# Layer norm statistics of an attention stage moved from VectorE to ScalarE and GpSimd, and the key spreads divided over two units

**Profile.** One profiled execution on the slowest core, in us unless ns is written; L12 is line 12 of the kernel. 1 busy time (PEld: TensorE's weight loads), 2 busy tenths in 40 slices (PEclk: granted clock), 3 DMA queues, 4 the chain that ended last, 5 costly groups with the idle time before them and its releaser, 6 DMA issues. The chain is left out here.

```text
span 490.2 us, 21950 instructions
## 1 busy us (share of the span) xinstructions
PE 445.0 (91%) x7770; PEld 330.8 (67%) x7771; DVE 407.7 (83%) x1426; ACT 284.4 (58%) x823; POOL 337.3 (69%) x460
## 2 busy tenths in 40 slices
PE   3899999999999999999999997859899999999980
PEld 2355656556566666656656564549899999999980
DVE  5499999999999999999999999745788877777671
ACT  3567667666766666666676675216555555555650
POOL 2434577788787787778878875633887887666673
PEclk9999999999999999999999999869999999999996
DMA  6634333433433433343343342455789988888800
GB/s 202 179 69 92 74 84 80 115 85 88 96 92 85 101 94 89 83 112 82 89 103 88 84 97 66 119 149 157 211 229 256 268 252 217 232 234 216 242 38 0
DMA packets 85470, 64.36 MB, mean 131 GB/s; under 512 B 41506, under 2 KB 73060, under 8 KB 85376
## 3 DMA queue, kind: packets, MB, share of 16 engines
q1 hardware_dynamic: 68736, 28.45, 24.9%
q10 hardware_dynamic: 12288, 26.05, 19.8%
q0 software_dynamic: 4352, 8.60, 4.9%
HBM read 49.18 MB, written 14.34 MB: 130 GB/s over the span
## 5 line engine op out<-in xcount | busy, mean ns | idle before, releaser
L972 ACT ACTIVATE hidT<-S,w_tile 128x128 f32<-128x128 f32 x284 | 81.2, 369 | 59.3 <-PE S L471 59.3
L947 ACT ACTIVATE k_own<-k_pad,cf_sb 128x256 f32<-128x256 f32 x256 | 108.7, 503 | 2.4 <-POOL k_pad L1055 2.3
L938 ACT ACTIVATE prob_t<-T 128x512 f32<-128x512 f32 x128 | 69.7, 595 | 51.3 <-PE T L396 51.2
L1115 POOL DMA_INDIRECT out<-done_rows,token_i x71 | 72.0, 1014 | 22.2 <-issue 19.0
L571 DVE TENSOR_REDUCE neg_max<-S 128x16 f32<-128x1024 f32 x64 | 77.6, 1212 | 3.0 <-PE S L386 3.0
L481 PE MATMUL T<-w_sb,hidT 128*128 x568 | 77.3, 279 | 1.0 <-ACT hidT L972 0.7
L577 DVE TENSOR_TENSOR below_max<-S,neg_max 128x1024 f32<-128x1024 f32 x64 | 77.8, 1215 | 0.1
L1082 POOL DMA_INDIRECT routed_rows<-row,place_i x64 | 69.0, 1078 | 11.5 <-issue 10.9
L471 PE MATMUL S<-rowsT,w_tile 128*128 128x128 f32 x568 | 76.8, 278 | 0.0
L1068 POOL TENSOR_TENSOR rstd<-veps,cf_sb 128x1 f32<-128x1 f32 x64 | 36.3, 568 | 56.9 <-DVE veps L611 56.7
L386 PE MATMUL S<-k_own,qT 64*32 64x512 f32 x1024 | 71.4, 615 | 0.0
(11 more groups left out here) (120 smaller groups left out, 705.9 us busy)
## 6 DMA issues: line engine op xcount, KB each, us to landing
w_tile<-w_with_b ACTq DMA_DIRECT2D x71, 322.0 KB, 4.3
v_own<-k_rows SPq DMA_DIRECT2D x128, 72.0 KB, 2.5
rows_in<-routed_rows SPq DMA_DIRECT2D x71, 66.0 KB
k_rows<-v_rows SPq DMA_DIRECT2D x32, 144.0 KB, 2.8
xT<-x_turned SPq DMA_DIRECT2D x32, 128.0 KB, 3.4
x_in<-in_x SPq DMA_DIRECT2D x32, 128.0 KB, 3.5
out<-done_rows,token_i POOLq DMA_INDIRECT x71
routed_rows<-row,place_i POOLq DMA_INDIRECT x64, 2.7
```

The costliest lines, as they stand in the source:

```text
L938: act.activation(prob_t[:, u % 2, 4 * half:4 * half + 4].rearrange("p n q -> p (n q)"), T[:, half], ACT.Exp, scale=SCALE).then_inc(prob_re ...
L947: ins = act.activation(k_own[:, b % 2, h, SEG:], k_pad[:, b % 2, SEG:], ACT.Identity, scale=cfs("own8")[:, h:h + 1])
L972: ins = act.activation(hidT[:, j % 2, c * P:(c + 1) * P], S[:, j % 2, c * P:(c + 1) * P], ACT.Gelu, bias=w1_tile[:, j % W1_RING, FF + c:FF ...
L1115: nc.gpsimd.indirect_dma_start(out=out_rows, out_offset=bass.IndirectOffsetOnAxis(ap=token_i[:, j:j + 1], axis=0), in_=done_rows[:, j], in ...
```

**Starting point.**

- time, median of three: 494.48 us (491.56 to 495.85)
- profiled execution: time: 492.13 us
- profiled execution: span: 490.2 us
- mean granted TensorE clock: 0.977
- busy: TensorE matmul, weight load: 445.0 us (91%), 330.8 us (67%)
- busy: VectorE: 407.7 us (83%)
- busy: ScalarE: 284.4 us (58%)
- busy: GpSimd: 337.3 us (69%)

**Reference program.**

```python
def _layernorm(x, axis=-1, eps=1e-05):
    m = jnp.mean(x, axis=axis, keepdims=True)
    v = jnp.var(x, axis=axis, keepdims=True)
    return (x - m) / jnp.sqrt(v + eps)

x = L0_attn_x
x = _layernorm(x + _L0_attn_ref(x, L0_attn_Wq, L0_attn_Wkv, L0_attn_Wo, L0_attn_bo, L0_attn_Wo0, L0_attn_bo0), axis=-1)
x = _layernorm(x + _L0_ffn_ref(x, L0_ffn_wr, L0_ffn_br, L0_ffn_w1, L0_ffn_b1, L0_ffn_w2, L0_ffn_b2), axis=-1)
```

**Patch.** The mean comes from an Identity pass of ScalarE with scale -1/128 whose results are summed (negated mean), the squared deviations from a Square pass with that as bias. GpSimd multiplies the sum by 1/128 and adds epsilon in one operation, and then adds the negated mean where it subtracted the mean. VectorE's three operations for this are gone. The eight key spreads of a batch are divided: three in the even unit, after its statistics, and five in the following odd unit, after its statistics.

```diff
--- before.py
+++ after.py
@@ -161,7 +161,8 @@
         attn = sb("attn", [P, 2, P])
         turned_sb = sb("turned_sb", [P, 2, P])
         resid = sb("resid", [P, ROWS, OUT])
-        stats, mean_var = sb("stats", [P, 2, 6]), sb("mean_var", [P, 4, 2])
+        unused = sb("unused", [P, P])
+        neg_mean, square_sum = sb("neg_mean", [P, ROWS, 1]), sb("square_sum", [P, ROWS, 1])
         veps, rstd = sb("veps", [P, 4, 1]), sb("rstd", [P, ROWS, 1])
         row = sb("row", [P, ROWS, ROW])
         scaled, score, at_top, keyed = (sb(n, [P, 4, 8]) for n in ("scaled", "score", "at_top", "keyed"))
@@ -211,8 +212,8 @@
             sem(n) for n in ("scores_made", "max_ready", "shifted", "scores_turned", "prob_ready"))
         values_made, inverse_ready, attn_ready, attn_turned, turned_ready, out_made = (
             sem(n) for n in ("values_made", "inverse_ready", "attn_ready", "attn_turned", "turned_ready", "out_made"))
-        resid_ready, stats_ready, mv_ready, veps_ready, rstd_ready, row_ready = (
-            sem(n) for n in ("resid_ready", "stats_ready", "mv_ready", "veps_ready", "rstd_ready", "row_ready"))
+        resid_ready, mean_ready, square_ready, veps_ready, rstd_ready, row_ready = (
+            sem(n) for n in ("resid_ready", "mean_ready", "square_ready", "veps_ready", "rstd_ready", "row_ready"))
         setup_turned, setup_ready, extra_made, extra_ready, scaled_ready = (
             sem(n) for n in ("setup_turned", "setup_ready", "extra_made", "extra_ready", "scaled_ready"))
         score_ready, top_ready, at_top_ready, keyed_ready, ktop_ready, chosen_ready = (
@@ -598,18 +599,6 @@
                     dve.wait_ge(row_ready, u - ROWS + 1)
                 dve.tensor_tensor(resid[:, u % ROWS], M1[:, O_AT:O_AT + OUT], x_bias[:, u // 2 % 2, u % 2], ALU.add).then_inc(resid_ready, 1)
 
-            def deviation_parts(u):
-                dve.wait_ge(resid_ready, u + 1)
-                dve.bn_stats(stats[:, u % 2], resid[:, u % ROWS, 0:P]).then_inc(stats_ready, 1)
-
-            def deviation(u):
-                dve.wait_ge(stats_ready, u + 1)
-                dve.bn_aggr(mean_var[:, u % 4], stats[:, u % 2]).then_inc(mv_ready, 1)
-
-            def add_eps(u):
-                dve.wait_ge(mv_ready, u + 1)
-                dve.tensor_scalar(veps[:, u % 4], mean_var[:, u % 4, 1:2], EPS, None, ALU.add).then_inc(veps_ready, 1)
-
             def every(a):
                 return a.unsqueeze(1).to_broadcast([P, 4, 8])
 
@@ -725,10 +714,6 @@
                 elif t == 1:
                     sum_places(g - 1)
                     add_residual(last)
-                    deviation_parts(last)
-                elif t == 2:
-                    deviation(last)
-                    add_eps(last)
                 elif t == 5:
                     scale_score(g)
                     add_score(g)
@@ -867,8 +852,6 @@
                     add_residual(k - 1)
                 if g2 is not None:
                     add_score(g2)
-                if k >= 1:
-                    deviation_parts(k - 1)
                 if g2 is not None:
                     top_score(g2)
                 if k >= UNITS - 2:
@@ -879,14 +862,10 @@
                     full_tiles()
                 if k % 2 and (k + 5) // 2 < BATCHES:
                     rotate_sin((k + 5) // 2)
-                if k >= 1:
-                    deviation(k - 1)
                 if k % 2 and (k + 5) // 2 < BATCHES:
                     rotate_cos((k + 5) // 2)
                 if g2 is not None:
                     find_top(g2)
-                if k >= 1:
-                    add_eps(k - 1)
                 if g2 is not None:
                     key_experts(g2)
                 if g2 is not None:
@@ -937,6 +916,14 @@
                     act.wait_ge(values_made, u - 1)
                 act.activation(prob_t[:, u % 2, 4 * half:4 * half + 4].rearrange("p n q -> p (n q)"), T[:, half], ACT.Exp,
                                scale=SCALE).then_inc(prob_ready, 1)
+
+            def deviation(u):
+                act.wait_ge(resid_ready, u + 1)
+                act.activation(unused[:, :], resid[:, u % ROWS, 0:P], ACT.Identity, scale=-1.0 / P,
+                               accum_out=neg_mean[:, u % ROWS]).then_inc(mean_ready, 1)
+                act.wait_ge(mean_ready, u + 1)
+                act.activation(unused[:, :], resid[:, u % ROWS, 0:P], ACT.Square, bias=neg_mean[:, u % ROWS],
+                               accum_out=square_sum[:, u % ROWS]).then_inc(square_ready, 1)
 
             def spread_k(b, lo, hi):
                 if lo == 0:
@@ -1005,14 +992,16 @@
             for k in range(UNITS):
                 if k >= 1:
                     copy_turned(k - 1)
-                if k % 2 and (k + 3) // 2 < BATCHES:
-                    spread_k((k + 3) // 2, 0, 3)
                 if k >= 8 and k % 4 == 0:
                     positions((k - 8) // 4)
                 exponentials(k, 0)
                 exponentials(k, 1)
                 if k % 2 == 0 and k // 2 + 1 < BATCHES:
                     copy_v(k // 2 + 1)
+                if k >= 1:
+                    deviation(k - 1)
+                if k % 2 == 0 and (k + 4) // 2 < BATCHES:
+                    spread_k((k + 4) // 2, 0, 3)
                 if k % 2 and (k + 3) // 2 < BATCHES:
                     spread_k((k + 3) // 2, 3, HALF)
                 if k == UNITS - 4:
@@ -1032,6 +1021,8 @@
                     copy_turned(UNITS - 1)
                 elif lo == 2:
                     positions(GROUPS - 2)
+                elif lo == 3:
+                    deviation(UNITS - 1)
                 elif lo == 12:
                     positions(GROUPS - 1)
                 elif lo == STATIC - 1:
@@ -1064,6 +1055,8 @@
                 nc.gpsimd.tensor_tensor(x_bias[:, b % 2, :, 0:P], x_in[:, b % 2], bo_sb[:, :, :], ALU.add).then_inc(x_bias_ready, 1)
 
             def normalise(u):
+                pool.wait_ge(square_ready, u + 1)
+                nc.gpsimd.tensor_scalar(veps[:, u % 4], square_sum[:, u % ROWS], 1.0 / P, EPS, ALU.mult, ALU.add).then_inc(veps_ready, 1)
                 pool.wait_ge(veps_ready, u + 1)
                 nc.gpsimd.tensor_tensor(rstd[:, u % ROWS], veps[:, u % 4], cfs("half"), ALU.pow).then_inc(rstd_ready, 1)
                 if u >= ROWS:
@@ -1071,8 +1064,8 @@
                     nc.gpsimd.tensor_scalar(row[:, u % ROWS, DIM:DIM + 1], row[:, u % ROWS, DIM:DIM + 1], 1.0, float(ROWS * P),
                                             ALU.mult, ALU.add).then_inc(token_set, 1)
                 pool.wait_ge(rstd_ready, u + 1)
-                nc.gpsimd.tensor_scalar(row[:, u % ROWS, 0:P], resid[:, u % ROWS, 0:P], mean_var[:, u % 4, 0:1], rstd[:, u % ROWS],
-                                        ALU.subtract, ALU.mult).then_inc(row_ready, 1)
+                nc.gpsimd.tensor_scalar(row[:, u % ROWS, 0:P], resid[:, u % ROWS, 0:P], neg_mean[:, u % ROWS], rstd[:, u % ROWS],
+                                        ALU.add, ALU.mult).then_inc(row_ready, 1)
 
             def send(u):
                 g = u // 4
```

**Effect.** Change in run time: +4.8%.

| | before | after |
|---|---|---|
| time, median | 494.01 us (491.56 to 495.85, 4 runs) | 517.08 us (516.09 to 519.79, 4 runs) |
| ratio | | 1.0479, 95% interval 1.0415 to 1.0542 |
| span of the profiled execution | 490.2 us | 518.0 us |

A forecast was written before the change was run, and what follows sets the result against it. The prediction took a loop of latencies through each 128-token unit to bound the attention stage, although VectorE and TensorE showed as nearly always busy. It summed 494.5 - 5 + 17 + 1 to about 507 us, 8 times in 10 between 495 and 517.

The forecast's parts named there:

- the sign and the place: Attention stage: slower by over 1%, chance 0.73, through ScalarE's queue between the exponentials and the key spreads.
- The main cause: Odd unit's queue on ScalarE: passes push back the copy of the turned attention, output product waits, about 17 us.
- the size of the passes: ScalarE, two dependent passes over 128 columns: estimated 0.55 to 0.7 us a unit, from a 260 ns copy.
- VectorE's relief: Units that pick experts, one in four: VectorE late by some 0.35 us; 14 such units give about 5 us.
- the 1 us that the sum allowed for them: The other unit, three spreads behind the passes: projection hides most of the later copy, 0 to 3 us, summed as 1.
- GpSimd's extra operation: GpSimd, attention statistics: the added operation was said to fit its gaps; no cost in the sum.

**Why the prediction was wrong.**

The prediction had the sign and the place right and the size wrong: 507 us with a range up to 517, where 517.08 was measured. Its sum foresaw 13 us of loss; the measured loss was 23, and 27.8 between the two profiled executions. In what follows a unit is 128 tokens, its time runs from the attention transpose of the unit before to its own, and the sums are over the 49 units from 10 to 58 of the profiled executions. They took 231.2 us before and 255.1 after.

**The main cause, as predicted.** ScalarE works in order, and the copy of an odd unit's transposed attention, which the even unit's loop waits for, stood behind five key spreads that ended just when the copy was due: before, it started 0.11 us after its transpose had ended (219.42 against 219.31). The two statistics passes were put ahead of the spreads, the copy started 0.85 us after its transpose had ended (218.97 against 218.12), and TensorE idled for it. Its idle time ahead of that output product went from 5.5 to 31.1 us. When three of the five spreads were moved into a stretch where ScalarE was idle, with the statistics still on ScalarE and GpSimd, that idle time fell to 1.0 us and the kernel took 492.1 us, the time of the kernel before (ratio 1.0015, 0.9989 to 1.0041). With the statistics moved and the spreads left as they had been the kernel took 517.4 us.

**The step that failed: the size of the passes.** The prediction took 0.55 us of delay for each pair of units, from a copy of the same width at 260 ns, doubled, and 17 us for 31 of them. The passes hold the queue for 0.84 us: 326 and 403 ns, each followed by an instruction of about 0.2 us that reads the sum, and the second pass must wait for the first sum. Even units that pick no experts grew from 4.42 to 5.25 us, by 0.83; over 31 that is an estimated 26 us in place of 17. With the two passes kept but not summed they took 0.65 us of the queue and these units 5.06: both fell by 0.19 us, so these units follow ScalarE's queue one to one.

**The term that was missing.** In one unit of four, an even one, VectorE also picks experts. Once the copy, and with it the residual, came later, VectorE's small score addition fell together with GpSimd's addition of the next keys, and took 0.78 us where it had taken 0.18. VectorE then came to its reciprocal 0.74 us after the values product had ended. Moving that one operation ahead, with nothing else changed, brought the picking units from 5.63 to 5.25 us, and the kernel to 512.2 us; the intervals of the two kernels' times overlap, so it is the units that show it. Of the 23.9 us that the 49 units lost, 18.6 stay with the addition moved ahead (249.8 us) and belong to the late copy, and 5.3 go with it.

**The gain was overstated.** The prediction gave 5 us for VectorE's relief, from one picking unit in which VectorE was 0.35 us late. Over all of them the picking units were only 0.14 us longer than the other even ones (4.56 against 4.42), so 14 of them could give about 2 us, and the changed kernel, where TensorE waited for ScalarE anyway, kept none of it. Without the three operations, and with nothing in their place, the kernel took 485.7 us, 6 us less; 1.6 us of that lie in the 49 middle units and 4.3 behind them, for a reason that was not sought. VectorE was busy for 97% of the middle of the stage, and that did not make it the bound.

**What held.** The odd units: the later copy there hides behind a projection, and they stayed within 0.02 us of 4.95 in every kernel, so the 1 us that the sum allowed for them was not needed. Dividing the key spreads alone changed nothing (ratio 0.999). GpSimd's extra operation of 0.19 us fitted: in 100 us it waited 22.6 us for ScalarE's sum, and no other engine waited for it in the attention stage.

**What to carry to other kernels.**

Room on average is not room at a place: before work moves to an engine at 58% busy, look in the timeline at what stands next in its queue, when that is due, and whether it already starts on the edge; then put the new work, or some of the old, into the stretch where the engine waits. A queue that is 97% busy is worth little if the loop closes elsewhere. And a delay shifts the other engines against one another, so look for operations that will now meet.

**What the runs showed of the hardware.**

- A ScalarE pass with a summed output is two instructions in the trace, the second of about 0.2 us. With the sums left out, two dependent passes over 128 columns took 0.65 us of the queue and not 0.84.
- VectorE operations on 32 columns with two SBUF inputs were held while GpSimd ran an addition of two 256-column inputs: 0.78 us for 0.18 where the hold ended with the first of two such additions in a row, 1.43 us where it ended with the second. VectorE's maximum, 1.21 us out of PSUM, ran beside GpSimd's second addition at its usual length. Not every overlap holds: in the kernel after, VectorE's multiplication of two SBUF inputs started at 218.53, inside GpSimd's row operation (218.38 to 218.87), and took its usual 0.18 us. The Trainium skill, in "GPSIMD Engine Reference", section "1. Specifications", says that GpSimd's SBUF interfaces are shared with VectorE and that contention comes with VectorE instructions that have two SBUF inputs or run in a 2-port mode. The traces agree in so far as the operations that were held, 0.78 us for 0.18, had two SBUF inputs.
- GpSimd's row operation took 806 ns as subtract and multiply and 454 ns as add and multiply, on the same 128 columns. With the statistics left out the subtracting form still took 806 ns, so VectorE's statistics were not what made it long. The change also took the mean from another buffer, and no run parts that from the form. GpSimd was not on the loop, and this gained nothing here.
